# Both score products of a full self attention on stacks of bf16 parts, with the negated maxima as three more rows

### Which function is being tuned?

```python
def attention(x, w_qkv, b_qkv, w_o, b_o):
    B, T, D = x.shape
    dh = D // N_HEADS
    qkv = x @ w_qkv + b_qkv
    q, k, v = jnp.split(qkv, 3, axis=-1)
    ...
    scores = jnp.einsum('bqhd,bkhd->bhqk', q, k) / jnp.sqrt(jnp.float32(dh)).astype(x.dtype)
    probs = jax.nn.softmax(scores, axis=-1)
    ctx = jnp.einsum('bhqk,bkhd->bqhd', probs, v).reshape(B, T, D)
    return ctx @ w_o + b_o
...
h = x + attention(layer_norm(x, ln1_w, ln1_b), w_qkv, b_qkv, w_o, b_o)
```

### What does the change do?

Queries and keys of a whole batch are projected at once. Each is split into three bf16 parts (the first batch's queries by VectorE, all else by GpSimd), the parts are stored to DRAM by head, and are read back into QX and KX: 72 rows, of which rows 24i to 24i+23 hold part i of the queries three times beside the three parts of the keys. Both score products contract these rows; the key-side one takes three more, the three bf16 parts of the negated maxima (GpSimd splits them, a DMA for each part writes them) against rows of ones in KX. The padded weights, the bias columns and the f32 operands QG and KG go. The lead of the maxima is 28 tiles instead of 24. The ones are set by GpSimd at the end of the cross attention before.

```diff
+        def head(u, j):
+            b, g = divmod(u, GROUPS)
+            return (b % 2) * H + g * GH + j
...
+        def split_pool(pool, sem, done, full, part):
+
+            nc.gpsimd.tensor_copy(part(0), full).then_inc(sem, 1)
+            pool.wait_ge(sem, done + 1)
+            nc.gpsimd.tensor_tensor(full, full, part(0), ALU.subtract).then_inc(sem, 1)
+            pool.wait_ge(sem, done + 2)
+            nc.gpsimd.tensor_copy(part(1), full).then_inc(sem, 1)
+            pool.wait_ge(sem, done + 3)
+            nc.gpsimd.tensor_tensor(full, full, part(1), ALU.subtract).then_inc(sem, 1)
+            pool.wait_ge(sem, done + 4)
+            nc.gpsimd.tensor_copy(part(2), full).then_inc(sem, 1)
 
         with nc.Block() as block:
             @block.sync
             def _(sp):
-                if early is not None:
-                    early(sp)
-                for u in range(STEPS):
-                    sp.wait_ge(s_nm, u + 1)
-                    for j in range(GH):
-                        sp.dma_start(QG[CW * j + HD8:CW * j + HD8 + 1, u % 3, :].rearrange("a (k q) -> a k q", q=P),
-                                     NMT[j * QT:(j + 1) * QT, u % 2, :]).then_inc(s_row, 16)
-                sp.wait_ge(s_row, rows_all * STEPS)
+                def write_parts(b):
+                    for w, s_split, first in ((0, s_qsplit, s_first), (1, s_ksplit, None)):
+                        if w == 0 and b == 0:
+                            sp.wait_ge(s_first, SPLIT_OPS)
+                        elif w == 0:
+                            sp.wait_ge(s_qsplit, SPLIT_OPS * b)
+                        else:
+                            sp.wait_ge(s_ksplit, SPLIT_OPS * (b + 1))
+                        for i in range(NPART):
+                            sp.dma_start(scratch[b, w, i].rearrange("d h t -> h d t"),
+                                         PARTS[:, b % 2, w, i, :]).then_inc(s_written[b], 16)
+
+                def load_heads(b, heads, sem):
+                    slot = slice((b % 2) * H + heads.start, (b % 2) * H + heads.stop)
+                    for i in range(NPART):
+                        rows = slice(NPART * HD8 * i, NPART * HD8 * (i + 1))
+                        sp.dma_start(KX[rows, slot, :], scratch[b, 1].rearrange("j d h t -> d j h t")[:, :, heads, :])\
+                            .then_inc(sem, 16)
+                        one = scratch[b, 0, i].rearrange("(d a) h t -> d a h t", a=1)[:, :, heads, :]
+                        sp.dma_start(QX[rows, slot, :], one.broadcast_to([HD8, NPART, heads.stop - heads.start, S]))\
+                            .then_inc(sem, 16)
+
+                def load_maxima(u):
+                    sp.wait_ge(s_nsplit, SPLIT_OPS * (u + 1))
+                    for i in range(NPART):
+                        first = head(u, 0)
+                        sp.dma_start(QX[ROWS + i:ROWS + i + 1, first:first + GH, :].rearrange("a h (k q) -> a (h k) q", q=P),
+                                     NMP[:, u % 2, i, :]).then_inc(s_row[u % 2], 16)
+
+                write_parts(0)
+                sp.wait_ge(s_written[0], loads_all)
+                for g in range(GROUPS):
+                    load_heads(0, slice(g * GH, (g + 1) * GH), s_group[g])
+                write_parts(1)
+                sp.wait_ge(s_written[1], loads_all)
+                load_heads(1, slice(0, H), s_batch[1])
+                load_maxima(0)
+                for t in range(STEPS):
+                    b, g = divmod(t, GROUPS)
+                    if t + 1 < STEPS:
+                        load_maxima(t + 1)
+                    if g == 3 and b + 2 < B:
+                        write_parts(b + 2)
+                    if g == 0 and 1 <= b < B - 1:
+                        sp.wait_ge(s_written[b + 1], loads_all)
+                        sp.wait_ge(s_st, TILES * GROUPS * b)
+                        load_heads(b + 1, slice(0, H), s_batch[b + 1])
...
+                def split_queries(b):
+                    pool.wait_ge(s_qout, b + 1)
+                    if b >= 2:
+                        pool.wait_ge(s_written[b - 2], loads_all)
+                    split_pool(pool, s_qsplit, SPLIT_OPS * (b - 1), FULL[:, b % 2, 0, :], lambda i: PARTS[:, b % 2, 0, i, :])
+
+                def split_keys(b):
+                    pool.wait_ge(s_kout, b + 1)
+                    if b >= 2:
+                        pool.wait_ge(s_written[b - 2], loads_all)
+                    split_pool(pool, s_ksplit, SPLIT_OPS * b, FULL[:, b % 2, 1, :], lambda i: PARTS[:, b % 2, 1, i, :])
+
+                def split_maxima(u):
+                    pool.wait_ge(s_nm, u + 1)
+                    if u >= 2:
+                        pool.wait_ge(s_row[u % 2], rows_all * (u // 2))
+                    split_pool(pool, s_nsplit, SPLIT_OPS * u, NMT[:, u % 2, :], lambda i: NMP[:, u % 2, i, :])
...
+                split_keys(0)
+                split_queries(1)
+                split_keys(1)
+                pool.wait_ge(weights.loaded, w_all)
+                split_maxima(0)
+                for t in range(STEPS):
+                    b, g = divmod(t, GROUPS)
+                    if g == 3 and b + 2 < B:
+                        split_queries(b + 2)
+                    if t + 1 < STEPS:
+                        split_maxima(t + 1)
+                    if g == 0:
+                        with_bias(b)
+                    if g == 3 and b + 2 < B:
+                        split_keys(b + 2)
+                    if g == 2 and b:
                         residual_and_scales(b - 1)
...
                 def score(m):
                     u, i = divmod(m, TILES)
+                    b, g = divmod(u, GROUPS)
                     qt, j = divmod(i, GH)
-                    if i == 0:
-                        pe.wait_ge(s_qout, u + 1)
-                        pe.wait_ge(s_kout, u + 1)
+                    if i == 0 and b == 0:
+                        pe.wait_ge(s_group[g], loads_all)
+                    if i == 0 and b and g == 0:
+                        pe.wait_ge(s_batch[b], loads_all)
                     if m >= 3:
                         pe.wait_ge(s_max, m - 2)
-                    nc.tensor.matmul(MBANKS[m % 3], QG[head(j, CW), u % 3, qt * P:(qt + 1) * P], KG[head(j, CW), u % 3, :],
+                    h = head(u, j)
+                    nc.tensor.matmul(MBANKS[m % 3], QX[0:ROWS, h, qt * P:(qt + 1) * P], KX[0:ROWS, h, :],
                                      start=True, stop=True).then_inc(s_m, 1)
...
                 def score_by_key(m):
                     t, i = divmod(m, TILES)
                     kt, j = divmod(i, GH)
-                    j = (j + 2) % GH
                     if i == 0:
-                        pe.wait_ge(s_row, rows_all * (t + 1))
+                        pe.wait_ge(s_row[t % 2], rows_all * (t // 2 + 1))
                     if m >= 3:
                         pe.wait_ge(s_exp, m - 2)
-                    nc.tensor.matmul(KBANKS[m % 3], KG[head(j, CW), t % 3, kt * P:(kt + 1) * P],
-                                     QG[head(j, CW), t % 3, :], start=True, stop=True).then_inc(s_st, 1)
+                    h = head(t, j)
+                    nc.tensor.matmul(KBANKS[m % 3], KX[0:ROWS + NPART, h, kt * P:(kt + 1) * P], QX[0:ROWS + NPART, h, :],
+                                     start=True, stop=True).then_inc(s_st, 1)
...
+                pe.wait_ge(weights.loaded, w_all)
+                for b in range(2):
+                    queries(b)
+                    keys(b)
                 values(0)
-                queries(1)
-                keys(1)
                 for m in range(MAXIMA_LEAD):
                     score(m)
-                turn_maxima(0)
+                    if m == TILES + 3:
+                        turn_maxima(0)
                 for m in range(ALL):
                     t, i = divmod(m, TILES)
                     b, g = divmod(t, GROUPS)
@@ -664,16 +741,15 @@
                         score(m + MAXIMA_LEAD)
                     score_by_key(m)
                     if i % GH == GH - 1 and m >= TILES // 2 - 1:
-                        w = m // GH - 1
-                        value_products(w)
-                    if i == 0 and t + 2 < STEPS:
-                        queries(t + 2)
-                    if i == 4 and t + 2 < STEPS:
-                        keys(t + 2)
-                    if i == 7 and t:
+                        value_products(m // GH - 1)
+                    if i == 0 and g == 3 and b + 2 < B:
+                        queries(b + 2)
+                    if i == 4 and g == 3 and b + 2 < B:
+                        keys(b + 2)
+                    if i == 6 and t + 1 < STEPS:
+                        turn_maxima(t + 1)
+                    if i == 9 and t:
                         turn_heads(t - 1)
...
+                nc.vector.tensor_scalar(weights.BQK[:, 0:1], weights.BQK[:, 0:1], ISQ8, None, ALU.mult).then_inc(s_bias, 1)
                 keys_out(0)
+                dve.wait_ge(s_qout, 1)
```

(146 more changed lines are left out.)

9 lines of the change are left out of this document (1 added, 8 removed).

### What did one profiled run look like?

The page is one execution under the profiler, slowest core; times in us unless marked ns, Lnnn a source line. Parts: engine busy times, 40 slices in busy tenths (PEclk is TensorE's granted clock), DMA queues, the critical chain, the costliest instruction groups (busy, mean ns, idle before and its releaser), DMA issues. The chain is left out here.

```text
span 2118.3 us, 31066 instructions
## 1 busy us (share of the span) xinstructions
PE 1782.2 (84%) x9935; PEld 982.5 (46%) x9958; DVE 1268.8 (60%) x3981; ACT 1016.8 (48%) x2074; POOL 143.0 (7%) x228
## 2 busy tenths in 40 slices
PE   4177777486599899979999499999999989979997
PEld 2044444254232222247777144544545455656664
DVE  7398886564555566523333686677666745765445
ACT  3188884264025555534333277667566733332221
POOL 2000001100300000000000200000000002330000
PEclk7599998598579999989999699999999998999999
DMA  1533400430000000010000200000000000000000
GB/s 56 83 43 40 45 0 3 70 51 10 0 1 1 2 1 1 1 31 21 17 14 11 80 1 1 1 1 1 1 1 1 1 1 3 1 8 16 23 15 28
DMA packets 46253, 36.27 MB, mean 17 GB/s; under 512 B 11733, under 2 KB 42682, under 8 KB 46138
## 3 DMA queue, kind: packets, MB, share of 16 engines
q1 hardware_dynamic: 46137, 34.80, 9.1%
HBM read 28.86 MB, written 5.77 MB: 16 GB/s over the span
## 5 line engine op out<-in xcount | busy, mean ns | idle before, releaser
L765 DVE TENSOR_REDUCE c_NM<-ps_s 128x1 f32<-128x512 f32 x256 | 168.0, 686 | 124.5 <-PE ps_s L587 124.4
L1780 ACT ACTIVATE d_PT<-ps_t 128x512 f32<-128x512 f32 x256 | 150.6, 589 | 105.4 <-PE ps_t L1696 105.4
L1771 ACT ACTIVATE d_PR<-d_PR,d_NM 128x512 f32<-128x512 f32 x256 | 184.1, 719 | 32.8 <-DVE d_NM L1842 32.8
L2582 DVE SCALAR_TENSOR_TENSOR X<-ps_t,GATE,X 128x128 f32<-128x128 f32 x272 | 76.7, 345 | 185.0 <-PE ps_t L2507 184.9
L587 PE MATMUL ps_s<-c_KG,c_QG 32*128 32x512 f32 x512 | 184.4, 677 | 0.8 <-DVE c_NM L765 0.8
L993 ACT ACTIVATE a_PR<-a_PR,a_NM 128x128 f32<-128x128 f32 (+3 forms) x256 | 130.0, 556 | 78.2 <-DVE a_NM L974 78.2
L1842 DVE CUSTOM_DVE_ANT_0 d_PR<-ps_s,d_BH 128x512 f32<-128x512 f32 x256 | 165.4, 684 | 0.3 <-PE ps_s L1687 0.2
L903 PE MATMUL ps_t<-ident,a_PR 128*128 128x128 f32 x640 | 116.1, 291 | 50.1 <-ACT a_PT L917 37.5
L604 PE MATMUL ps_t<-c_QG,c_KG 32*128 32x512 f32 x340 | 151.3, 637 | 1.3 <-ACT c_PT L707 1.3
L2544 ACT ACTIVATE f_HT<-ps_s,f_BE 128x512 f32<-128x512 f32 x128 | 87.9, 687 | 129.0 <-PE ps_s L2497 128.3
L707 ACT ACTIVATE c_PT<-ps_t 128x512 f32<-128x512 f32 x170 | 98.8, 598 | 101.4 <-PE ps_t L604 61.6
(11 more groups left out here) (339 smaller groups left out, 3140.7 us busy)
## 6 DMA issues: line engine op xcount, KB each, us to landing
QX<-split_parts SPq DMA_DIRECT2D x72, 128.0 KB
KX<-split_parts SPq DMA_DIRECT2D x36, 128.0 KB
f_W<-in_L_ffn_w SPq DMA_DIRECT2D x16, 256.0 KB, 3.1
split_parts<-a_PARTS SPq DMA_DIRECT2D x8, 384.0 KB, 10.4
g_W<-in_L_ffn_w SPq DMA_DIRECT2D x24, 128.0 KB, 2.3
split_parts<-b_PARTS SPq DMA_DIRECT2D x4, 384.0 KB, 10.3
X<-in_x SPq DMA_DIRECT2D x4, 256.0 KB
c_QG<-c_NMT SPq DMA_DIRECT2D x64, 2.0 KB
```

The costliest lines, as they stand in the source:

```text
L765: nc.vector.tensor_reduce(NM[:, u % 2, j, qt:qt + 1], MBANKS[m % 3], AX.X, ALU.max, negate=True).then_inc(s_max, 1)
L1771: nc.scalar.activation(PR[:, n % RING, e, :], PR[:, n % RING, e, :], ACT.Exp, scale=-1.0, bias=NM[:, n % RING, e:e + 1], accum_out=DEN[:, ...
L1780: nc.scalar.activation(PT[:, g % 2, e, :, qt * P:(qt + 1) * P], c.ps_t[:, e, :].rearrange("p (k q) -> p k q", q=P), ACT.Copy).then_inc(tak ...
```

### How fast was the old version?

| what | value |
|---|---|
| time, median of 3 | 2125.24 us |
| span of the profiled execution | 2118.3 us |
| TensorE / VectorE / ScalarE / GpSimd busy | 84% / 60% / 48% / 7% |
| steady part of this attention, 620 to 680 us | PE 54.63, DVE 34.88, ACT 29.68 us of 60, granted clock 1.00 |
| first scores, 580 to 600 us | PE 20.00, DVE 14.69 us of 20, granted clock 0.55 |
| one batch of stack loads (2.36 MB) of the first attention, 150 to 158, 158 to 190 and 190 to 198 us | 29, 61 to 68 and 6 GB/s, DMA share at most 0.57: about 37 us |

### What happened to the run time?

Faster: a run takes 3.5% less time than it did.

The changed kernel takes 2049.14 us (median of four runs, 2048.40 to 2050.88) against 2125.40 us before (also four runs; the first three of them gave 2125.24): 76.3 us less, a ratio of 0.9647 (95% interval 0.9634 to 0.9660). The profiled execution took 2048.4 us, its span is 2046.7 us.

A forecast was written before the change was run, and what follows sets the result against it. TensorE, in rounds with VectorE and ScalarE, was taken to set the pace: sixteen steps at 14.5 us save 78 us, the start gives back 18 to 20, net minus 60, hence 2066 us, range 2040 to 2105.

The forecast's parts named there:

- its 32 scores: TensorE in each attention step: 32 scores as single bf16 instructions take about 8 us, 0.25 each.
- 14.5 us: Attention step: falls from 19.4 to 14.5 us, 232 us for sixteen, 78 us saved.
- turns and projections: TensorE in each attention step: turns of the heads and projections add 1.5 to 2 us.
- the price of the loads: Stack loads before the scores: priced near the 512 KB weight loads, about 8 to 12 us a batch.
- the way to a slower kernel: Stack loads at 37 us a batch: start 60 us later, kernel about 2145 us; chance of slower 0.06.
- that stall: Maxima rows queued behind later loads: two later steps stalled by 18 us each, if loads take 37 us a batch.
- The start: Up to and just after the first key-side score (about 615 instead of 604 us): 18 to 20 us given back.
- the half clock: TensorE's half clock after the pause at the start: costs 3 us.
- The ones memset: GpSimd setting the ones: adds up to 5 us to the stage before.

### Why was the prediction right, and which terms were off?

**The main cause is the score products as single bf16 instructions.** The prediction said so: TensorE sets the step, and its 32 scores shrink. Two f32 instructions a score became one, and the step of the attention went from 19.4 to 14.0 us. Declaring the old kernel's score operands bf16, and nothing else, cut the stretch from the first to the last score by 91.5 us and the kernel by 91.7 us, to 2030.8 us; the whole change cut that stretch by 77.4 us and the kernel by 76.3. That run rounds the scores to one part and keeps the old layout, so it shows the idea and not the stacks. For the stacks themselves there is another: with 24 f32 projection products put back into the changed kernel, as many as it had shed, the stretch was still 59.6 us shorter than before (277.1 against 336.7). The Trainium skill, "FP8 and Floating Point Precision", section "TensorE Precision Notes", gives a true f32 product four passes through the array. The old trace agrees roughly: a round of four f32 scores began at 701.26 us and made way for the value products at 702.33, 1.07 us, where a bf16 product of 512 columns takes 0.22. Four passes of 0.22 us would be 0.88, an estimate by that page, so the trace shows somewhat more.

A full round of four f32 scores thus costs 0.27 us a score, not much more than the 0.22 of a stack. The old kernel lost by rounds that were not full. In its step from 652 to 672 us the 32 scores went out in eleven rounds, five of four and six of two, and a round of two takes nearly as long. One of two in the kernel before (start us, us), with the projection behind it:

```profile
663.34 0.69 PE L587 MATMUL ps_s<-c_KG,c_QG 32*128 32x512 f32 x1
663.35 0.69 PE L604 MATMUL ps_s<-c_QG,c_KG 32*128 32x512 f32 x1
663.88 0.59 PE L587 MATMUL ps_s<-c_KG,c_QG 32*128 32x512 f32 x1
...
664.40 0.70 PE L564 MATMUL ps_f<-XT,c_WP 128*128 128x512 f32 x1
```

Eleven rounds of about 1 us are some 11 us a step, an estimate from these rows. The stacked scores take 7.0.

**The step was sized well at 14.5 us, but by two errors that met.** The prediction counted 8 us of scores, 4.3 of value products and 1.5 to 2 of the rest. Measured: 14.0 us on average; undisturbed steps in the middle take about 13.2 and two take 19.5. Undisturbed, the scores go out at 0.22 us each, 7.0 us a step, and not 0.25: 1 us too much. The two stalls behind later loads, which the sum left out, put 13.6 us back over sixteen steps, about 0.85 us each. The agreement is luck to that extent. That TensorE sets the pace held: the products put back, whose results nothing reads, took 22.6 us of TensorE and lengthened the stretch by 17.8 us.

**The projections had no term of their own.** The prediction folded them into the 1.5 to 2 us of "turns and projections" and never named their saving. The change projects a whole batch at once, 8 products where there were 32. Leaving the old ones out from the fourth step on, with their copies, gave 30.8 us with f32 scores and 17.5 us with bf16 scores. They are the second cause. With bf16 score operands and without these projections, both in the old kernel, the stretch from the first to the last score fell by 109.0 us.

**The change kept 77.4 of these 109.0 us, and the rest can be named.** From the first score to the first key-side score the changed kernel takes 35.6 us, the old kernel with both 18.3. Most of these 17.3 us go to the first maxima rows, which stand in the DMA queue behind the second batch's store and load (its lead of maxima is also four tiles longer). Leaving out the loads of the third and fourth batch in the changed kernel gave 13.6 us between the first and the last key-side score; without them the sixteen steps take 210.1 us, against 209.4 for the old kernel with both. 17.3 and 13.6 are 30.9 of the 31.6 us.

**The step that failed is the price of the loads.** The prediction took the 512 KB weight loads as a pattern (each landed 3.4 to 6.8 us after its issue) and said 8 to 12 us a batch. Those loads fill 128 rows, the stacks' only 24; no run tries another shape, so why the stacks load more slowly stays open. The second batch's six loads were issued from 596.5 us and the rows behind them let TensorE start at 616.2 us: about 19 us for 2.36 MB. That is better than the first attention's 37 us, which the prediction had named as the way to a slower kernel (about 2145 us), so that did not come true. It is long enough, though, that maxima rows queued behind two later loads reached TensorE 4.2 and 3.9 us late. The prediction knew of that stall, but put it only into that slower case and not into its own sum.

**The start was priced at 18 to 20 us and cost 12.6, with the half clock not counted.** The first key-side score came 12.6 us later than before. The ones memset on GpSimd, priced at up to 5 us, delayed the next stage's weight loads from 511.3 to 517.4 us, 6.1 us. The split, the store and the first group's load cost nothing net: from the last copy of the transposed input to the first score it took 24.1 us, against 26.3 before, because padding the weights and making bias columns went. From there to the first key-side score it took 35.6 us, 9.2 more than before, most of it the wait for the first maxima rows. The half clock, priced at 3 us, lies behind that point, inside the sixteen steps: TensorE worked at 0.50 for 14.7 us there, and for 5.8 us in the kernel before. By these durations I estimate 4 to 5 us.

So the kernel came out 17 us under the 2066 us forecast: the sixteen steps gave 86.6 us where 78 were forecast, and the start took about 6 us less than its price. The other 2 us are within what one execution and the next differ by.

**Why moving one DMA did not help.** With the first maxima rows issued ahead of the second batch's transfers the first key-side score came at 600.2 instead of 616.2 us, and the kernel took 2047.1 us, the same as without. The load had to run anyway, and now stood ahead of the second step's rows, which stopped TensorE for 5.1 us. A pause also costs more than its length. Behind each one TensorE was granted 0.50 of its clock, 1.2 GHz: for 14.7 us after the long one, until 630.9 us, and for 5.2 and 5.8 us after the later ones. With the rows moved, a second pause so near the first left TensorE at 0.50 for 26 us of work in all.

### What carries over to other kernels?

When f32 products pace a stage, try first what the one-pass type alone gives, with the layout left as it is: here that run, which gives up precision, went 18 us below the real change, and the distance is what stacks, stores and loads cost, less what the change saved on projections. Price loads by their rate for rows of that shape, and write down, for every small transfer that a step waits for, which large one stands ahead of it in the same queue. Here small transfers moved past one large transfer met it again one step later. Whether cutting the large one up would help was not tried.

### What did the runs show of the hardware?

Scores of different heads on separate 32-row groups start together in bf16 as in f32 (three starts at 707.20 us, the next at 707.42), whereas the stacked 72-row scores follow at 0.22 us each. The Trainium skill, "TensorEngine Tiling (Array Packing)", section "Key Properties", says that such tiles load and multiply in parallel; the traces agree. The old layout in bf16, with every projection still in, keeps a step of 14.2 us and leaves TensorE idle for 12.3 of 60 us (700 to 760 us), while the stacks leave it 2 of 56. That fits scores running side by side; what paces the step of that run was not tested (VectorE is busy 50.2 of the 60 us).

VectorE and GpSimd took longer when both split parts. In the changed kernel's timeline:

```profile
563.19 0.42 DVE L185 CAST c_PARTS<-c_FULL 128x512 bf16<-128x512 f32 x1
563.64 0.98 DVE L188 TENSOR_TENSOR c_FULL<-c_FULL,c_PARTS 128x512 f32<-128x512 f32 x1
564.16 1.47 POOL L518 TENSOR_TENSOR c_FULL<-c_FULL,c_PARTS 128x512 f32<-128x512 f32 x1
564.66 1.26 DVE L190 CAST c_PARTS<-c_FULL 128x512 bf16<-128x512 f32 x1
```

The same cast takes 0.42 us, and 1.26 us while GpSimd's subtraction runs; that subtraction takes 1.47 us here and 1.15 when VectorE splits nothing. The Trainium skill, "SBUF — State Buffer", section "SBUF: two separate sides", calls the port pair of the two engines an exclusive lock; the casts fit that, and no run here isolates it.

While stacks were loaded, the DMA share stayed near a half (0.54 from 694 to 700 us, at 154 GB/s). The Trainium skill, "DMA: Bandwidth & Descriptors", section "Why a DMA increments its semaphore by 16 and not by 1", says that a DMA is spread over the largest number of engines up to 16 that divides both sides' slowest dimension. That dimension is 8 in DRAM and 24 rows in SBUF here, which would make it 8 of 16 engines. The share agrees, but no run tried another shape.
